# Graph layers on one core: edge rows kept by edge slot, and a dense pass that stores only its result

## What was changed

Tables hold rows by edge slot (tile x 128 + position), not by node. While the dense pass runs, GpSimd scatters the slot of each destination's last edge into a node map of 51200 integers and then reads the map for every source and destination: a node with incoming edges is found in the table's upper half, any other at the edge's own slot in the lower half. The dense pass keeps x, x1 and y in one buffer of nine groups and stores y alone. Its h comes out transposed from the product (weights stationary, 512 nodes moving), so that its transposes are gone, and y has one PSUM bank for both halves. L0 tiles store their source rows and their sums before the norm; the first attention pass gathers them through the map, adds the bias, takes the norm, and computes h for the source rows. Key and value projections are one product of 512 columns. Values go through DRAM beside x @ Ws.

```diff
-        x1_table = nc.dram_tensor("x1_table", [N, D], F32).ap()
-        h_table = nc.dram_tensor("h_table", [N, D], F32).ap()
+        z_table = nc.dram_tensor("z_table", [2 * SLOTS, D], F32).ap()
+        h_table = nc.dram_tensor("h_table", [2 * SLOTS, D], F32).ap()
+        x1_dst = nc.dram_tensor("x1_dst", [SLOTS, D], F32).ap()
+        self_val = [nc.dram_tensor(f"self_val{l}", [SLOTS, 2 * D], F32).ap() for l in range(2)]
+        node_map = nc.dram_tensor("node_map", [MAP, 1], I32).ap()
...
+            def node_rows_step(k):                       # GpSimd, three a group
+                if k < TILES:
+                    scatter(node_map, N, dst_row[:, k:k + 1], last_idx[:, k:k + 1], map_written)
+                elif k < 3 * TILES:
...
+                    gather(at[:, t:t + 1], node_map, index[:, t:t + 1], MAP, map_read)
...
+            def moments(which, g, k):                    # VectorE
...
+                for j in range(J):
+                    last = nc.vector.bn_stats(d_st[:, which, j, :], d_x[:, g % DB, j * D:(j + 1) * D])
+                last.then_inc((x_stats, y_stats)[which], 1)
+                dve.wait_ge((x_stats, y_stats)[which], g + 1)
...
+            def y_rows(g, m):
...
+                dve.wait_ge(y_psum, 2 * g + m + 1)
+                c = slice(m * 2 * D, (m + 1) * 2 * D)
+                nc.vector.tensor_tensor(d_x[:, g % DB, c], Y_BANK[:, :], d_x[:, g % DB, c], ALU.add).then_inc(y_sum, 1)
...
+            for o in range(-3, TILES + 3):
+                factors(o + 2)                           # waits for ScalarE's square root
+                g_rows(o - 2)
+                moments(0, o + 3, o + 3)
+                h_low(o)
+                x1_low(o + 1)
+                g_low(o + 1)
...
+                    equal(o + 2).then_inc(g_eq, 1)
+                y_rows(o - 1, 0)
+                y_rows(o - 1, 1)
+                moments(1, o - 1, o + 3)
...
+            def h_product(g):                            # TensorE
...
+                for m in range(2):
+                    if g:
+                        pe.wait_ge(hT_lo, 2 * (g - 1) + m + 1)
+                    o = D + m * P
+                    nc.tensor.matmul(H_BANK[m][:, :], bias_mm[:, 0, o:o + P], ones_bf[:, :], start=True, stop=False)
+                    for d, w in PASSES:
+                        for kk in range(2):
+                            last = nc.tensor.matmul(H_BANK[m][:, :], w_qs[0][:, w, kk, o:o + P],
+                                                    d_x1T[:, g % 2, d, kk * GROUP:(kk + 1) * GROUP],
+                                                    start=False, stop=(d, w, kk) == (HI, HI, 1))
...
+            def y_product(g, m):
...
+                if g or m:
+                    pe.wait_ge(y_sum, 2 * g + m)
+                for jj in range(2):
...
+                    dst = Y_BANK[:, jj * D:(jj + 1) * D]
...
+            for o in range(-1, TILES + 1):
+                h_product(o)
+                x1_transposes(o + 1)
+                g_transposes(o + 1)
+                y_product(o - 1, 0)
+                messages(o)
+                y_product(o - 1, 1)
+                g_sums(o - 1)
...
+                    project(t, KV_BANK[q][:, :], bias_mm[:, 2 * l + 1, :], w_kv[l], 0, 0).then_inc(a_kv, 1)
+                    if l == 0:                           # first attention pass
+                        pe.wait_ge(e_out, u + 1)
+                        project(t, AE_BANK[q][:, 0:D], bias_mm[:, 0, D:2 * D], w_qs[0], D, 0).then_inc(hs_psum, 1)
```

More of the change, by code:

```diff
@@ L47 @@
 GROUPS = -(-N // GROUP)
-DB = EB
+DB = 9
+M_DB = 2
+MAP = 400 * P
 LN_EPS = 1e-5
@@ L98, in build @@
         GD = J * D
[L99 to L124, removed]
+        d_x = sb("d_x", [P, DB, GD])
+        d_x1T = sb("d_x1T", [P, 2, 2, GD], F32R)
+        d_hT = sb("d_hT", [P, 2, 2, GD], F32R)
         d_st = sb("d_st", [P, 2, J, 6])
@@ L197, in build @@
[L197 to L268, removed]
-        class Chain:
-            def __init__(self, eng, s, item, steps):
-                self.eng, self.s, self.base, self.steps, self.j = eng, s, item * steps, steps, 0
-            def add(self, ins):
-                self.j += 1
-                ins.then_inc(self.s, 1)
-                if self.j < self.steps:
-                    self.eng.wait_ge(self.s, self.base + self.j)
@@ new lines, in build, with landed, reused @@
+        n_biased, n_stats, n_var, n_dev, n_inv, n_factor, n_done = (
+            sem(f"n_{n}") for n in ("biased", "stats", "var", "dev", "inv", "factor", "done"))
+        hs_out = sems("hs_out")
+        hs_psum, hs_done = sem("hs_psum"), sem("hs_done")
+        res_in, res_added = sems("res_in"), sem("res_added")
+        o_stats, o_var, o_dev, o_inv, o_factor = (sem(f"o_{n}") for n in ("stats", "var", "dev", "inv", "factor"))
+        def landed(t):
+            return 16 * (t // EB + 1)
+        def reused(eng, s, t, n, times=1):
+            if t >= n:
+                eng.wait_ge(s, (t - n + 1) * times)
@@ new lines, in dense_base, with rows_of, chain, add @@
+        def dense_base(g):
+            return N - GROUP if g == GROUPS - 1 else GROUP * g
+        def node_rows(t, base, lo=0):
+            return t[base + lo * J:base + P * J, :].rearrange("(p j) d -> p (j d)", j=J)
+        def rows_of(t, at, n=P):
+            return t[at:at + n, :]
+        def chain(eng, s, base, steps):
+            at = [base]
+            def add(ins):
+                ins.then_inc(s, 1)
+                at[0] += 1
+                if at[0] < base + steps:
+                    eng.wait_ge(s, at[0])
+            return add
@@ L312, in build, with all_landed @@
+        def all_landed(eng, group, total, n=EB):
+            for b in range(n):
+                eng.wait_ge(group[b], 16 * len(range(b, total, n)))
         block = ctx.enter_context(nc.Block())
@@ L391, in _ @@
-            run(sp, first_pass, GROUPS, 3, 5, TILES - GROUPS)
-            all_over(sp, G0, "spilled")
-            def reload(i, o):
-                if skip(i, o, TILES):
-                    return
-                t, k, b = at(i, o, EB)
-                if not (isinstance(i, int) and o < 2 * EB):
-                    sp.wait_ge(slot["scattered"][b], 16 * (k - 1))
-                rows, what = redo_buffer(o)
-                sp.dma_start(rows[:, b, :], tile_of(x1_spill, t)).then_inc(slot[what][b], 16)
@@ new lines, in _ @@
+            for o in range(-3, TILES + 4):
+                if o + 3 < TILES:
+                    reused(sp, g_T, o + 3, EB)
+                    load_attr(o + 3, a["attr_256"], 2 * ED)
+                if 0 <= o + 2 < TILES:
+                    reused(sp, g_eq, o + 2, EB)
+                    load_row(o + 2)
+                if o + 5 >= 4:
+                    load_x(o + 5)
+                store_src(o + 1)
+                store_y(o - 2)
+                store_z(o - 3)
+            sp.wait_ge(g_T, TILES)
@@ L482, in _ @@
-            for b in range(DB):
-                for stored in (x1_stored, h_stored, y_stored):
-                    pool.wait_ge(stored[b], all_uses(b, GROUPS))
-            def redo(i, o):
-                rows, what = redo_buffer(o)
-                def reloaded(t, k, b):
-                    pool.wait_ge(slot[what][b], 8 * i + 16 * (R0["before"][what] + o // (2 * EB) + 1))
-                scatter(R0, x1_table, rows, reloaded, i, o)
-            run(pool, redo, TILES, EB, 1)
-            all_over(pool, R0, "scattered")
@@ new lines, in _, with gather_rows, bias_rows, weigh @@
+                bias(o + 4)
+                gather_src(o + 3)
+                gather_dst(o + 1)
+                if o == 0:
+                    pool.wait_ge(map_set, 16)
+                if o >= 0:
+                    for k in range(3):
+                        node_rows_step(3 * o + k)
+            for l in range(2):
+                pool.wait_ge(rows_known, 2)
+                if l == 0:
+                    all_landed(pool, rows_out, TILES)
+                    all_landed(pool, table_out, TILES)
+                else:
+                    all_landed(pool, hs_out, TILES)
+                    all_landed(pool, table_out, 2 * TILES)
+                def gather_rows(t):
+                    if not 0 <= t < TILES:
+                        return
+                    u = l * TILES + t
+                    b = t % EB
+                    reused(pool, a_T, u, EB)
+                    if l == 0 and t >= EB:
+                        pool.wait_ge(rows_out[b], landed(TILES + t - EB))
+                    table = h_table if l else z_table
+                    gather(e_sd[:, b, 0, :], table, src_at[:, t:t + 1], 2 * SLOTS, src_in[b])
+                    gather(e_sd[:, b, 1, :], table, dst_at[:, t:t + 1], 2 * SLOTS, dst_in[b])
+                def bias_rows(t):
+                    if not 0 <= t < TILES:
+                        return
+                    u = l * TILES + t
+                    b = t % EB
+                    pool.wait_ge(src_in[b], landed(TILES + u))
```

(185 more changed lines are left out.)

1165 lines of the change are left out of this document (578 added, 587 removed).

## The program it belongs to

```python
edge_index = stack([src, dst])              # 12500 edges, sorted by dst; 50000 nodes of 256 floats
# L0: message sum, normalised by the degree
m = x[src] @ W0[:256] + edge_attr_256 @ W0[256:]
x = layernorm(x + segment_sum(m * rsqrt(deg)[dst], dst) + b0)
# L1: two attention convolutions
def conv(x, edge_attr, Wq, Wk, Wv, We, Ws, ...):
    q, k, v, e = x @ Wq + bq, x @ Wk + bk, x @ Wv + bv, edge_attr @ We + be
    alpha = (q[dst] * (k[src] + e)).reshape(E, 4, 64).sum(-1) / 8
    ex = exp(alpha - segment_max(alpha, dst)[dst])
    w = ex / (segment_sum(ex, dst)[dst] + 1e-16)
    return segment_sum((v[src] + e) * w, dst) + x @ Ws + bs
out = layernorm(x + conv2(relu(conv1(x))))  # 50000 x 256
```

## Baseline

| | |
|---|---|
| time, median of 3 runs | 2623.28 us (2620.19 to 2631.12) |
| the profiled execution | 2613.63 us, span 2611.8 us |
| TensorE (PE) busy | 2151.0 us, 82% |
| VectorE (DVE) busy | 1870.6 us, 72% |
| ScalarE (ACT) busy | 1473.0 us, 56% |
| GpSimd (POOL) busy | 1481.8 us, 57% |
| DMA | 461.39 MB, mean 177 GB/s |
| chain that ended last | PE 66%, DVE 13%, DMA 9%, issue 8% |

### One profiled run, no edit

The page is one execution under the profiler, slowest core; times in us unless marked ns, Lnnn a source line. Parts: engine busy times, 40 slices in busy tenths (PEclk is TensorE's granted clock), DMA queues, the critical chain, the costliest instruction groups (busy, mean ns, idle before and its releaser), DMA issues.

```text
span 2611.8 us, 50948 instructions
## 1 busy us (share of the span) xinstructions
PE 2151.0 (82%) x15078; PEld 1867.0 (71%) x15078; DVE 1870.6 (72%) x6645; ACT 1473.0 (56%) x3485; POOL 1481.8 (57%) x1606
## 2 busy tenths in 40 slices
PE   4999999999999999900799999755569999994553
PEld 3999999999999999800688888622248888882221
DVE  7889889999898889800455555566646666668997
ACT  4888888888888888700244444332224444444554
POOL 5444444444444444267544444277777777755775
PEclk9999999999999999955899999855569999995555
DMA  6777777777777777456333333244444444443443
GB/s 209 228 257 244 258 255 239 250 250 236 256 255 255 254 251 248 166 181 194 108 111 111 111 112 111 65 135 136 136 121 143 146 144 143 145 120 98 140 141 105
DMA packets 281430, 461.39 MB, mean 177 GB/s; under 512 B 42794, under 2 KB 199510, under 8 KB 281156
## 3 DMA queue, kind: packets, MB, share of 16 engines
q1 hardware_dynamic: 233156, 332.95, 38.6%
q0 software_dynamic: 48000, 125.19, 16.6%
HBM read 231.66 MB, written 232.24 MB: 178 GB/s over the span
## 4 chain that ended last, share of the span: by engine, by line
PE 66%; DVE 13%; DMA 9%; issue 8%; POOL 1%; ACT 1%; SPq 1%; DVEq 0%; POOLq 0%; ACTq 0%
PE bank L1120 21%; PE bank L1027 18%; DMA e_row<-in_dst_rows 7%; PE bank L1008 6%; PE bank L1070 4%; DVE e_zo L978 4%; PE bank L1117 4%; PE bank L1102 3%; PE bank L1024 3%; PE bank L1130 3%; PE bank L1040 2%; DVE d_st L745 2%; PE bank L1056 1%; DMA x_table<-e_dst,last_idx 1%; PE bank L1103 1%
## 5 line engine op out<-in xcount | busy, mean ns | idle before, releaser
L441 POOL TENSOR_TENSOR d_x<-d_x,b_all 128x1024 f32<-128x1024 f32 x98 | 234.8, 2396 | 483.5 <-DMA d_x<-in_x 477.2
L1040 PE MATMUL bank<-e_rhs,e_eq 128*128 128x260 f32 (+1 forms) x600 | 303.9, 602 | 213.0 <-DVE e_eq L798 108.7
L777 DVE TENSOR_TENSOR e_inT<-bank,e_inT 128x512 fp32r<-128x512 f32 x300 | 206.6, 689 | 324.3 <-ACT e_inT L579 315.5
L1040 PEld LDWEIGHTS bank<-e_rhs,e_eq 128*128 128x128 f32 x600 | 130.8, 271 | 356.0 <-DVE e_eq L798 185.4
L1120 PE MATMUL bank<-w_kv,e_inT 128*128 128x256 f32 x2400 | 379.1, 294 | 0.0
L1120 PE MATMUL bank<-w_qs,e_inT 128*128 128x512 f32 x1200 | 354.1, 431 | 0.0
L1027 PE MATMUL bank<-w_qs,d_hT 128*128 128x256 f32 x2352 | 341.4, 295 | 0.0
L1027 PE MATMUL bank<-w_qs,d_x1T 128*128 128x256 f32 x2352 | 341.1, 295 | 0.0
L1027 PEld LDWEIGHTS bank<-w_qs,d_x1T 128*128 128x128 f32 x2352 | 309.2, 191 | 11.5
L1120 PEld LDWEIGHTS bank<-w_kv,e_inT 128*128 128x128 f32 x2400 | 311.6, 191 | 2.4
L1027 PEld LDWEIGHTS bank<-w_qs,d_hT 128*128 128x128 f32 x2352 | 310.3, 191 | 1.1
(11 more groups left out here) (136 smaller groups left out, 5234.0 us busy)
## 6 DMA issues: line engine op xcount, KB each, us to landing
d_x<-in_x SPq DMA_DIRECT2D x98, 512.0 KB, 6.3
x_table<-d_x SPq DMA_DIRECT2D x97, 512.0 KB, 4.9
h_table<-d_h SPq DMA_DIRECT2D x97, 512.0 KB, 7.4
out<-d_y SPq DMA_DIRECT2D x97, 512.0 KB, 2.7
self_spill<-e_zo SPq DMA_DIRECT2D x200, 128.0 KB
e_res<-self_spill SPq DMA_DIRECT2D x200, 128.0 KB, 2.2
e_row<-in_dst_rows SPq DMA_DIRECT2D x300, 64.0 KB, 3.2
e_attr<-in_attr SPq DMA_DIRECT2D x100, 128.0 KB
```

Source lines behind the costliest of these rows:

```text
L441: nc.gpsimd.tensor_tensor(v, v, b0_all[:, None, :].to_broadcast([P, J, D]), ALU.add).then_inc(x_biased, 1)
L777: last = nc.vector.tensor_tensor(dst[:, b % 2, LO, :], psum, dst[:, b % 2, HI, :].bitcast(F32), ALU.subtract)
L1040: nc.tensor.matmul(tot[:, 0:width], e_eq[:, b, :], rhs[:, b, 0:width], start=True, stop=True).then_inc(s["tot"], 1)
```

## Measured

Change in run time: +7.1%.

The changed kernel takes 2808.76 us (median of 4 runs, 2804.72 to 2814.51); the kernel before took 2621.74 us beside it. The ratio is 1.0714, 95% interval 1.0672 to 1.0757: 7% slower. The profiled execution took 2810.23 us, its span is 2808.4 us.

A forecast was written before the change was run, and what follows sets the result against it. TensorE was taken to set the dense pass before, a TensorE-VectorE ring after, and TensorE the first attention pass. From 2623 us, less 125, plus 80, 84 and 20, came 2682; predicted 2685 us, 2570 to 2770 in 8 cases of 10.

The forecast's parts named there:

- the ring: Dense pass: VectorE's two adds and TensorE's half 1 wait on each other through one PSUM bank; 11.5 us a group, 80 us more.
- the sum of the prediction: Whole kernel: 2623 - 125 + 80 + 84 + 20 = 2682 us.
- The hole: Between dense and first attention pass: 160 us of reading back and scattering stored rows; about 125 us go, 20 left.
- eight fewer transposes: Dense pass, TensorE: 0.87 us a group less work, but the group was not expected to shrink to 9.8 us.
- VectorE's own round without its two waits: Dense pass: about 8.6 us of VectorE work a group, plus 0.5 us for results awaited without other work between.
- The two waits: Dense pass, VectorE each group: 1.85 us for half 1 of the second product, 0.5 us for ScalarE's square root.
- seven more matmuls a tile: First attention pass, set by TensorE: computing h for source rows costs 0.84 us a tile, 84 us over 100 tiles.
- 20 us were added by judgement: Combining passes: loads of twice the bytes per tile add 20 us.
- The rival of the prediction: Dense pass: VectorE's ring closes within TensorE's 9.8 us, gaining 86 us; about 2515 us; faster by over 0.5% given 0.22.

## Looking back

### Why the prediction was right in direction and wrong in size

The prediction said slower, 2685 us, 62 us more than before. Measured were 187 us more. The main cause of the measured outcome is the one it named, a ring of waits between TensorE and VectorE in the dense pass, which grew by 147 us; but the ring is nearly twice as dear as was said. In the two profiled executions the sum of the prediction fell 138 us short: 67 in the dense pass, 57 in the combining passes and 18 in the second attention pass, less 4 in other stages.

- **The hole goes: right.** 125 us were forecast for the read-back and scatter that the change removes. The gap between the dense pass and the first attention pass fell from 144.9 to 17.6 us, by 127.3.
- **The dense pass: right mechanism, wrong size; this is the step that failed.** The prediction said that TensorE's eight fewer transposes would not count, because both halves of the second product share a PSUM bank and VectorE's two adds then close a ring of 11.5 us a group, 80 us over the pass. The pass grew by 147 us. Moving one line, so that VectorE adds the first half ahead of the low parts of x1 and not after them, took the kernel from 2808.8 to 2630.2 us and ended the dense pass 182.5 us earlier: the ring is shown. Two terms of its sum were wrong. The first is VectorE's own round without its two waits, put at 9.1 us (8.6 of work, 0.5 of results awaited): it is 9.52 us, 9.21 of work and 0.31 between instructions. The prediction took 1.1 us of small instructions off a mean of 9.7; in the group of the kernel before from 701.60 to 712.28 us VectorE was busy 9.28 us, so hardly anything came off. Neighbours that had overlapped (a reciprocal of 0.18 us at 701.60, the next step at 701.69) now stand one behind the other (0.20 us at 708.44, the next at 708.67). The two waits came out near: for the second half 2.00 us where 1.85 was said, for the square root 0.42 where 0.5 was said. Together this is 11.94 us. The second is a term that the sum did not have: TensorE's waits of about 2 us brought its granted clock to 0.94 in the pass, and a group in which it fell took 12.69 us. The mean was 12.36 us; the 0.4 us between it and 11.94 are some 40 us over 98 groups, an estimate from these two figures. With the line moved and the waits mostly gone the clock was 1.00.
- **The first attention pass: right number, half the reason.** Forecast were 84 us from seven more matmuls a tile on an engine that sets the pass; measured were 83. TensorE was full, as said (475.27 of 480 us). But leaving six of the seven out gained 5 us in the pass and nothing in the kernel (2810.2 us). VectorE was full too, which the forecast did not see; that its limit lay no higher than TensorE's is luck. Its multiplication of two SBUF inputs took 1.89 us (median) beside GpSimd's new bias add, and 0.41 in the second attention pass, where GpSimd adds nothing. With GpSimd's add cut to 8 of 256 columns as well, the multiplication took 0.42 us, the pass lost 56 us and the kernel took 2760.8 us. The Trainium skill, GPSIMD Engine Reference, section Key points, says that GpSimd shares its SBUF interfaces with VectorE, with contention for instructions with two SBUF inputs; the trace agrees, 1.89 against 0.41 us.
- **The combining passes: wrong.** 20 us were added by judgement for loads of twice the bytes; 52 and 25 us were measured. It was not the bytes. In the first of them SyncE, which starts the loads, asked for a tile's rows behind the waits of older tiles, and two tiles went round that loop in 5.68 us. Asking one tile earlier, with the same bytes, took the kernel to 2744.9 us, 64 less, and this pass to 217.0 us, under the 225.5 of before. What the second one lost is open but for 7 us. So a step put at 20 us by judgement was worth 77.
- **The second attention pass: left out of the sum, 18 us.** A tile takes 4.36 us where it took 4.17. Between a tile's transposes and the product that waits for their low parts TensorE now has 1.6 us of other products, where it had 2.0, and in the tile looked at that product starts 0.06 us after VectorE's low part is done (2303.77 and 2303.83 us). That this is the reason is argued from the trace; no run tried it.

The rival of the prediction, that VectorE's ring closes within TensorE's 9.8 us, did not hold as the kernel is written. With the one line moved a group took 9.96 us where VectorE's compare lay clear of GpSimd's bias add, and 10.47 in the mean: the compare, 0.28 us when clear, took 0.81 us in the mean, and the dense pass ended 36 us earlier than before the change and not 86. With the row loads also asked for earlier the kernel takes 2552.3 us, 0.9753 of the time before: the layout of the change was worth its price, and the order in two engines' programs lost it.

### What to carry to other kernels

When two uses of an output bank in one round share it, put the instruction that empties it right behind the point where the bank is filled, not at the end of its engine's list: an engine that runs its list in order makes every instruction between the two part of the other engine's wait. When a stage gets longer and no engine in it is full, look for a pair of waits that name each other. Before counting what a removed piece of work will give back, look whether a second engine is full in that stage too. When an instruction is moved, look at what runs beside it in its new place.

### What was not expected of the hardware

VectorE's 128x256 multiplication of two SBUF tensors took 1.89 us (median of 94) in the attention pass in which GpSimd ran a 128x512 add of 1.29 us for each tile, 0.41 us in the pass with no such add, and 0.42 when the add was narrowed to 8 columns a row. Wherever the two overlapped it ended 0.29 us after GpSimd's add, as if held until that add was over. The size of VectorE's instruction did not matter: where GpSimd's add fell on a step of 128x2 with both inputs in SBUF, 0.16 us when clear, that step took about 1.9 us, as here (GpSimd first):

```profile
1515.01 1.29 POOL L470 TENSOR_TENSOR e_sd<-e_sd,b_all 128x512 f32<-128x512 f32 x1
1514.32 2.01 DVE L891 SCALAR_TENSOR_TENSOR e_rs<-e_mv,e_rs 128x2 f32<-128x2 f32 x1
```

With one input in PSUM nothing was held. In the dense pass GpSimd's bias add ran from 699.21 to 701.61 us, and the two operations of 128x512 that VectorE began at 699.60 us beside it took 1.29 us together; all 196 of this kind took 0.68 to 0.69 us each.

TensorE's granted clock fell in the dense pass although no wait between 80 and 1040 us was longer than 2.6 us. In one group it fell after a wait of 2.03 us for the bank: 0.87 over that group, and six matmuls of 256 columns took 1.63 us in place of 0.95. In the group ahead of it, with a wait just as long, it stayed at 1.00. With one line moved and the waits mostly gone the clock was 1.00 over the whole stretch.
